# Expert stage of a decoder kernel: a unit's down products among the next unit's column blocks

## What was changed

The down products of unit m - 1 are issued in unit m: token tile j after column block j. Their operands must live longer, so the gated rows `hh`, `hl` become a ring of 7 blocks instead of 4, and `dhl` gets two sets. The memory for this comes from the split gate and up weights, which have one set now: as soon as block j of unit m is done, its columns of all four buffers are filled for unit m + 1, on ScalarE and GpSimd in pieces of 2 x 128 columns, two pieces per block on each; TensorE waits for the pieces of its block alone. `xs` has two buffers instead of three. `turn(m + 1)`, its copies and `low_rows` move behind block 2. VectorE evicts tile j of unit m - 1 between the product and the low half of block j. SP loads rows for unit m + 2 and then weights, and stores the result of unit m - 1 behind them. The last unit's down products stand alone at the end. The first gather moves from block 1 to block 2 of unit 9.

```diff
+    RING = 2 * FT - 1
-        gh, gl, uh, ul = ([r.sb(f"{n}{u}", [P, DH, F], F32R) for u in range(2)] for n in ("gh", "gl", "uh", "ul"))
+        gh, gl, uh, ul = (r.sb(n, [P, DH, F], F32R) for n in ("gh", "gl", "uh", "ul"))
+        dhl = [r.sb(f"dhl{u}", [P, FT, 2, D], F32R) for u in range(2)]
-        dhl = r.sb("dhl", [P, FT, 2, D], F32R)
+        x2 = r.sb("x2", [P, T, D])
-        hh, hl = (r.sb(n, [P, FT, S], F32R) for n in ("hh", "hl"))
+        hh, hl = (r.sb(n, [P, RING, S], F32R) for n in ("hh", "hl"))
-        xs = [r.sb(f"xs{j}", [P, T, D]) for j in range(3)]
-        x2 = r.sb("x2", [P, T, D])
+        xs = [r.sb(f"xs{u}", [P, T, D]) for u in range(2)]
...
-        def projection(m, i):
-
-            raw, high, low = ((wg, gh, gl), (wu, uh, ul))[i // DH]
-            return [of[m % 2][:, i % DH, :] for of in (raw, high, low)]
+        def block_of(j):
+
+            return slice(j * P, (j + 1) * P)
+
+        def projection(m, j, i):
+
+            raw, high, low = ((wg, gh, gl), (wu, uh, ul))[i]
+            return raw[m % 2][:, :, block_of(j)], high[:, :, block_of(j)], low[:, :, block_of(j)]
...
             part = slice(2 * i, 2 * i + 2)
-            return wd[m % 2][:, part, :], dhl[:, part, 0, :], dhl[:, part, 1, :]
+            return wd[m % 2][:, part, :], dhl[m % 2][:, part, 0, :], dhl[m % 2][:, part, 1, :]
...
         @block.sync
         def _(sp):
             def load(m):
-                sp.dma_start(xs[m % 3][:, :, :], tok(a["buf"][m * S:(m + 1) * S, :])).then_inc(ld[m % 3], 16)
-
-            for m in range(3):
+                sp.dma_start(xs[m % 2][:, :, :], tok(a["buf"][m * S:(m + 1) * S, :])).then_inc(ld[m % 2], 16)
+
+            for m in range(2):
...
+            def store(m):
+                sp.wait_ge(out_up, T * (m + 1))
+                sp.dma_start(tok(a["results"][m * S:(m + 1) * S, :]), out[m % 2][:, :, :]).then_inc(st[m % 2], 16)
+
             for m in range(NU):
                 if m + 2 < NU:
+                    sp.wait_ge(t_up, m + 1)
+                    load(m + 2)
                     sp.wait_ge(dl_up, 2 * m + 2)
-                    sp.wait_ge(gul_up, 2 * DH * (m + 1))
+                    sp.wait_ge(gul_up, 2 * FT * (m + 1))
                     sp.wait_ge(xl_up, DH * (m + 1))
                     k.load_expert(sp, a, m + 2, w_ld[m % 2])
-                sp.wait_ge(out_up, T * (m + 1))
-                sp.dma_start(tok(a["results"][m * S:(m + 1) * S, :]), out[m % 2][:, :, :]).then_inc(st[m % 2], 16)
-                if m + 3 < NU:
-                    load(m + 3)
-                if m == NU - 4:
+                if m == NU - 3:
                     sp.wait_ge(xl_up, DH * (NU - 2))
                     k.load_norm(sp, a, NU - 1, n_ld)
+                if m >= 1:
+                    store(m - 1)
+            store(NU - 1)
             sp.dma_start(k.cT0[:, :, :], a["ctxT"][0].rearrange("(h p) s -> p h s", p=P)).then_inc(k.cT0_ld, 16)
...
-            def low_projection(m, i):
-                raw, high, low = projection(m, i)
-                pool.wait_ge(guh_up, 2 * DH * m + i + 1)
-                pool.tensor_tensor(low, raw, high.bitcast(F32), ALU.subtract).then_inc(gul_up, 1)
+            def low_projections(m, j):
+                for i in range(2):
+                    raw, high, low = projection(m, j, i)
+                    pool.wait_ge(guh_up, 2 * (FT * m + j) + i + 1)
+                    pool.tensor_tensor(low, raw, high.bitcast(F32), ALU.subtract).then_inc(gul_up, 1)
...
+            for j in range(FT):
+                low_projections(0, j)
...
             for m in range(NU):
                 for j in range(FT):
-                    if m + 1 < NU and j < FT - 1:
-                        low_projection(m + 1, j)
+                    if m + 1 < NU:
+                        low_projections(m + 1, j)
                     if j < 2:
                         low_descent(m, j)
-                    elif j == 2 and m + 1 < NU:
-                        low_projection(m + 1, 3)
-                    if m == 9 and j == 1:
+                    if m == 9 and j == 2:
...
-            def high_projection(m, i):
-                raw, high, _ = projection(m, i)
+            def high_projections(m, j):
                 wait(act, w_ld[m % 2], 64 * (m // 2) - 16 * (m == NU - 1))
-                wait(act, gu_up, FT * (m - 1))
-                act.activation(high, raw, ACT.Copy).then_inc(guh_up, 1)
+                wait(act, gu_up, FT * (m - 1) + j + 1)
+                for i in range(2):
+                    raw, high, _ = projection(m, j, i)
+                    act.activation(high, raw, ACT.Copy).then_inc(guh_up, 1)
...
                 raw, high, _ = descent(m, i)
-                wait(act, d_up, T * m)
+                wait(act, d_up, T * (m - 1))
                 act.activation(high, raw, ACT.Copy).then_inc(dh_up, 1)
 
-            def high_hidden(m, j):
-                n = FT * m + j
+            def high_hidden(n):
                 act.wait_ge(hid_up, n + 1)
-                wait(act, d_up, T * m)
-                act.activation(hh[:, j, :], hid[n % 2][:, :], ACT.Copy).then_inc(hh_up, 1)
+                if n >= RING:
+                    act.wait_ge(d_up, T * ((n - RING) // FT + 1))
+                act.activation(hh[:, n % RING, :], hid[n % 2][:, :], ACT.Copy).then_inc(hh_up, 1)
...
-                    if m + 1 < NU and j < FT - 1:
-                        high_projection(m + 1, j)
-                    high_hidden(m, j)
+                    if m + 1 < NU:
+                        high_projections(m + 1, j)
+                    high_hidden(n)
                     if j < 2:
                         high_descent(m, j)
-                    elif j == 2 and m + 1 < NU:
-                        high_projection(m + 1, 3)
+                    if j == 2 and m < NU - 2:
+                        turn(m + 1)
...
-                if m < NU - 2:
-                    turn(m + 1)
...
+            def evict(m, t):
+                dve.wait_ge(d_up, T * m + t + 1)
+                wait(dve, st[m % 2], 16 * (m // 2))
+                dve.tensor_reduce(out[m % 2][:, t, :], ps_d[:, t % 2, :, :].rearrange("p i n -> p n i"), AX.X, ALU.add).then_inc(out_up, 1)
+
...
                     n = FT * m + j
                     dve.wait_ge(gelu_up, n + 1)
                     dve.tensor_tensor(hid[n % 2][:, :], hid[n % 2][:, :], ps_u[j % 2][:, :], ALU.mult).then_inc(hid_up, 1)
+                    if m >= 1:
+                        evict(m - 1, j)
                     dve.wait_ge(hh_up, n + 1)
-                    dve.tensor_tensor(hl[:, j, :], hid[n % 2][:, :], hh[:, j, :].bitcast(F32), ALU.subtract).then_inc(hl_up, 1)
+                    dve.tensor_tensor(hl[:, n % RING, :], hid[n % 2][:, :], hh[:, n % RING, :].bitcast(F32), ALU.subtract).then_inc(hl_up, 1)
+                    if j == 2 and m < NU - 2:
+                        low_rows(m + 1)
...
-                if m < NU - 2:
-                    low_rows(m + 1)
-                for t in range(T):
-                    if (m, t) == (NU - 1, 2):
-                        back()
-                    dve.wait_ge(d_up, T * m + t + 1)
-                    wait(dve, st[m % 2], 16 * (m // 2))
-                    dve.tensor_reduce(out[m % 2][:, t, :], ps_d[:, t % 2, :, :].rearrange("p i n -> p n i"), AX.X, ALU.add).then_inc(out_up, 1)
+            evict(NU - 1, 0)
+            evict(NU - 1, 1)
+            back()
+            evict(NU - 1, 2)
+            evict(NU - 1, 3)
...
-                pe.wait_ge(ld[m % 3], 16 * (m // 3 + 1))
+                pe.wait_ge(ld[m % 2], 16 * (m // 2 + 1))
...
-            def down(m, t, js):
-                if js[0] == 0:
-                    wait(pe, out_up, T * m + t - 1)
-                for j in js:
-                    pe.wait_ge(hl_up, FT * m + j + 1)
-                    if j % 2 == 0:
-                        pe.wait_ge(dl_up, 2 * m + j // 2 + 1)
-                    pe.matmul(ps_d[:, t % 2, :, :].rearrange("p i n -> p (i n)"), hh[:, j, t * P:(t + 1) * P],
-                              dhl[:, j, :, :].rearrange("p i n -> p (i n)"), start=(j == 0), stop=False)
-                    ins = pe.matmul(ps_d[:, t % 2, 1, :], hl[:, j, t * P:(t + 1) * P], dhl[:, j, 0, :], start=False, stop=(j == FT - 1))
-                if js[-1] == FT - 1:
-                    ins.then_inc(d_up, 1)
+            def down(m, t):
+                pe.wait_ge(hl_up, FT * (m + 1))
+                pe.wait_ge(dl_up, 2 * m + 2)
+                wait(pe, out_up, T * m + t - 1)
+                for j in range(FT):
+                    n = (FT * m + j) % RING
+                    pe.matmul(ps_d[:, t % 2, :, :].rearrange("p i n -> p (i n)"), hh[:, n, t * P:(t + 1) * P],
+                              dhl[m % 2][:, j, :, :].rearrange("p i n -> p (i n)"), start=(j == 0), stop=False)
+                    ins = pe.matmul(ps_d[:, t % 2, 1, :], hl[:, n, t * P:(t + 1) * P], dhl[m % 2][:, j, 0, :], start=False, stop=(j == FT - 1))
```

(56 more changed lines are left out.)

2 lines of the change are left out of this document (1 added, 1 removed).

## What the kernel has to compute

```python
h = _rms(buf, norm_w[:, None, :])
gate = jax.nn.gelu(jnp.einsum('ech,ehf->ecf', h, Wg), approximate=False)
up = jnp.einsum('ech,ehf->ecf', h, Wu)
buf_out = jnp.einsum('ecf,efh->ech', gate * up, Wd) + buf
```

## The kernel as it stood

| | |
|---|---|
| median of 3 runs | 1904.15 us (1902.89 to 1904.51) |
| the profiled execution | 1904.91 us |
| its span, first to last instruction | 1903.1 us |
| mean granted TensorE clock | 0.973 |
| TensorE busy | 1719.8 us, 90% |
| VectorE, ScalarE, GpSimd busy | 1378.3, 1077.2, 777.1 us |
| expert stage, first column block to last eviction | 989.8 to 1331.1 us |

### Its profile

One profiled execution on the slowest core, in us unless ns is written; L12 is line 12 of the kernel. 1 busy time (PEld: TensorE's weight loads), 2 busy tenths in 40 slices (PEclk: granted clock), 3 DMA queues, 4 the chain that ended last, 5 costly groups with the idle time before them and its releaser, 6 DMA issues. The chain is left out here.

```text
span 1903.1 us, 27375 instructions
## 1 busy us (share of the span) xinstructions
PE 1719.8 (90%) x8629; PEld 1084.7 (57%) x8629; DVE 1378.3 (72%) x3081; ACT 1077.2 (57%) x2760; POOL 777.1 (41%) x917
## 2 busy tenths in 40 slices
PE   7999978899998989999879899788669999999997
PEld 5565634455555555554457677677455666566553
DVE  2686589899999999998516655665567888886665
ACT  4335689999999999997234354344322333233220
POOL 2000055655766766676334345442533223312100
PEclk9999989999999999999999999999879999999999
DMA  6248841112223222223654344330421201200000
GB/s 221 75 158 280 274 120 49 58 56 79 78 65 94 72 73 85 72 81 100 229 187 144 111 133 156 121 115 20 154 84 39 72 23 50 50 16 13 12 12 23
DMA packets 164080, 183.38 MB, mean 96 GB/s; under 512 B 19652, under 2 KB 143803, under 8 KB 162912
## 3 DMA queue, kind: packets, MB, share of 16 engines
q1 hardware_dynamic: 157792, 165.46, 27.6%
q0 software_dynamic: 6144, 16.18, 2.8%
HBM read 119.01 MB, written 63.18 MB: 96 GB/s over the span
## 5 line engine op out<-in xcount | busy, mean ns | idle before, releaser
L933 POOL TENSOR_SCALAR xa_probs<-xa_probs,xa_small 128x512 f32<-128x512 f32 x512 | 345.7, 691 | 212.6 <-DVE xa_small L1097 212.6
L1006 ACT ACTIVATE xa_probs<-xa_ps_s,xa_small 128x512 f32<-128x512 f32 x512 | 363.0, 751 | 15.7 <-DVE xa_small L1103 14.7
L1103 DVE TENSOR_REDUCE xa_small<-xa_ps_s 128x2 f32<-128x1024 f32 x256 | 309.1, 1208 | 20.4 <-PE xa_ps_s L1383 20.0
L1396 PE MATMUL xa_ps_t<-xa_ident,xa_probs 128*128 128x128 f32 x2048 | 303.6, 283 | 11.4 <-DVE upper L763 4.0
L1396 PEld LDWEIGHTS xa_ps_t<-xa_ident,xa_probs 128*128 128x128 f32 x2048 | 229.6, 142 | 140.5 <-issue 28.8
L2808 PE MATMUL ta_ps_e<-late,ta_x5T 128*128 128x512 f32 x512 | 235.8, 594 | 1.4 <-DVE ta_acc L2531 1.4
L1383 PE MATMUL xa_ps_s<-xa_k,xa_q 96*128 96x512 bf16 x496 | 151.4, 387 | 42.5 <-ACT xa_probs L1006 42.0
L2531 DVE SCALAR_TENSOR_TENSOR ta_acc<-ta_ps_e,ta_gate,ta_acc 128x256 f32<-128x256 f32 x256 | 123.5, 482 | 67.3 <-PE ta_ps_e L2808 61.1
L2808 PEld LDWEIGHTS ta_ps_e<-late,ta_x5T 128*128 128x128 f32 x512 | 93.9, 189 | 96.8 <-issue 83.3
L765 ACT ACTIVATE late<-xa_ps_t 128x512 f32<-128x512 f32 x228 | 142.2, 661 | 5.1 <-PE xa_ps_t L1396 4.9
L1006 ACT ACTIVATION_READ_ACCUMULATOR xa_probs<-xa_ps_s,xa_small 128x1 f32 x512 | 138.0, 269 | 0.0
(11 more groups left out here) (439 smaller groups left out, 3732.5 us busy)
## 6 DMA issues: line engine op xcount, KB each, us to landing
scratch_qk_parts<-front_w_all SPq DMA_DIRECT2D x16, 768.0 KB, 5.8
xa_q<-scratch_qk_parts SPq DMA_DIRECT2D x186, 64.0 KB
xa_k<-scratch_qk_parts SPq DMA_DIRECT2D x186, 64.0 KB
scratch_buf<-late SPq DMA_DIRECT2D x8, 1024.0 KB, 5.4
early<-in_L_ffn_Wg SPq DMA_DIRECT2D x16, 512.0 KB, 4.1
early<-in_L_ffn_Wu SPq DMA_DIRECT2D x16, 512.0 KB, 5.1
early<-in_L_ffn_Wd SPq DMA_DIRECT2D x16, 512.0 KB, 5.4
ex_xs<-scratch_buf SPq DMA_DIRECT2D x16, 512.0 KB, 4.8
```

Source lines behind the costliest of these rows:

```text
L933: ins = pool.tensor_scalar(probs[n % NP][:, t, :], probs[n % NP][:, t, :], rinv[n % 2][:, t:t + 1], 1.0, ALU.mult, ALU.mult)
L1006: ins = act.activation(probs[n % NP][:, t, :], ps_s[j][:, t % 2, :], ACT.Exp, bias=nmax[n % 2][:, t:t + 1], accum_out=rsum[n % 2][:, t:t + 1])
L1103: dve.tensor_reduce(nmax[n % 2][:, 2 * j:2 * j + 2], ps_s[j][:, :, :], AX.X, ALU.max, negate=True).then_inc(max_up, 1)
L1396: ins = pe.transpose(ps_t[t % 2][:, i * P:(i + 1) * P], probs[m % NP][:, i, t * P:(t + 1) * P], ident[:, :])
```

## Forecast, written ahead of the run

TensorE's own instruction order was taken to bound the stage. Units 1 to 13 save 45.8 us, unit 0 5.8, the ends add 3.7: 47.9 us less than 1904.91, so 1857.0, median 1856; 8-in-10 range 1850 to 1871.

## On the chip

Run time went down by 2.2%.

The changed kernel takes 1860.68 us (median of 4 runs, 1859.96 to 1861.33), the kernel before beside it 1903.52 us; the ratio is 0.9777 (95% interval 0.9760 to 0.9794). The profiled execution took 1860.61 us (span 1858.8), 44.3 us less than the one of before; the forecast said 47.9 less. The expert stage, first block to last eviction, went from 341.3 us to 296.8 (988.00 to 1284.80).

The account below looks back on a forecast made before the run.

Parts of the forecast that it names:

- What bounds: Expert stage: bound by TensorE's own instruction order, not another engine's throughput; units of 20.93 us against 17.34 at full rate.
- The slowest hand-off: Last block of a unit: its low half, wanted by the first down 4.13 us later, keeps 0.7 us of cover.
- the price of 0.1 us in each unit for each 0.1 us beyond it: Unit border: with the cover gone, each 0.1 us late would cost 1.3 us over 13 units.
- Units 1 to 13: Thirteen units of the expert stage: 17.4 us each instead of 20.93, saving 45.8 us in all.
- the rows of the next unit: Behind block 2: copies and low halves done by 4.5 us, about 6 with combination work, before block 0 at 6.33.
- mean of 20.93: Time per unit before the change: 272.04 us over 13 units, from which the saving was reckoned.
- VectorE beside GpSimd: Low half in every block: might wait for GpSimd pieces on the shared port; nothing lost, or 0.3 to 1.5 us per unit.
- granted 0.86, which stays: Unit 0's blocks: 12.6 us, partly at 1.2 GHz, within a unit of 14.6 us; gain 5.8 us.
- Ends: Units 14 and 15 also take unit 13's downs: 5.7 more, 2.6 less for stalls, 0.6 for a wait; 3.7 us more.
- the margin of 2.1 us: Weight load: its last part lands at 18.6 us, ScalarE wants it at 20.7; expected cost nothing.
- The ring's wait: Block 3's high half waits 1.6 us for the previous unit's downs and ends at 2.25; nothing behind it is pressed.
- Hand-offs: Rival, chance 0.17: late low half, rows or weight pieces at unit borders cost 0.3 to 1.5 us per unit, 1860 to 1875.

Follow-up runs that it names:

- the kernel with three operations: Changed kernel plus three extra VectorE operations ahead of block 3's eviction, for the tiles of units 0 to 13: 1874.29 us, ratio 0.9835.
- `combine(0)` early: Changed kernel with early context transfer, 12 filling matmuls, and VectorE's first route-combination part in unit 8 instead of 10: 1849.97 us, ratio 0.9704.
- the kernel with pieces twice: Changed kernel with each GpSimd gate and up piece computed twice from unit 2's weights on: 1873.50 us, ratio 0.9824.
- thrice: Changed kernel with each GpSimd gate and up piece computed three times from unit 2's weights on: 1928.54 us, ratio 1.0116.

## Review

### Why the prediction was right, and where it was not

**What bounds.** TensorE's order of instructions did: in units 5 to 9 it is now busy 87.37 of 87.37 us, and putting the downs back alone gives back all the time. The slowest hand-off was the one named, with 0.98 us of cover instead of 0.7, and the price of 0.1 us in each unit for each 0.1 us beyond it was a little low (0.95 us a unit for 0.8, by the kernel with three operations).

**Units 1 to 13.** 229.09 us against 13 x 17.4 = 226.2. The step that failed: the rows of the next unit in the units with `combine`, "about 6, still inside". In unit 10 VectorE's timeline reads

```profile
1169.88 2.47 DVE L1886 TENSOR_TENSOR ex_hl<-ex_hid,ex_hh 128x512 fp32r<-128x512 f32 x1
1172.27 4.30 DVE L1797 TENSOR_SCALAR ex_z<-ex_x,route_s 128x256 f32<-128x256 f32 x4
1176.50 0.68 DVE L1882 TENSOR_TENSOR ex_hid<-ex_hid,ex_ps_u 128x512 f32<-128x512 f32 x1
...
1178.48 1.40 DVE L1869 SCALAR_TENSOR_TENSOR ex_xl<-ex_ps_t,nw,ex_xh 128x512 fp32r<-128x512 f32 x2
```

The forecast had added one combine part to an undisturbed chain; here a low half and the part both ran long beside GpSimd's backlog from the gathers, which it had reckoned only as late pieces. Unit 10 took 19.16 us, 1.7 too many; `combine(0)` early took them away. The other 1.2 us are 0.07 us per unit and two restarts. That the mean of 20.93 hid two kinds of units did no harm to the sum, but it hid where the gain is.

**VectorE beside GpSimd.** Of the operations that VectorE does for every block in the kernel with pieces twice, the evictions (from PSUM) take 0.675 to 0.693 us throughout and the products (one operand from PSUM) 0.668 to 0.690; the low half, the one that reads both operands from SBUF, takes 0.681 to 12.657. The Trainium skill, page "SBUF — State Buffer", section "Who interferes with whom", says that a VectorE instruction with two inputs in SBUF contends with a GpSimd instruction that reads SBUF, and that the lock on the shared pair is exclusive. The trace agrees on which operations wait. The forecast had taken from the same section of the Trainium skill that the loser waits for a whole instruction, which the section says of VectorE's two-port modes; here the low half waited for 16 in a row. The forecast's worst case, two pieces and 1.5 us per unit, was too mild in kind, and too severe for ordinary units, where GpSimd is idle 45% of the time.

**Unit 0.** 15.42 us instead of 14.6. The term "granted 0.86, which stays" was mis-sized: it was 0.80 in this execution, and 1.00 with 12.91 us in another of the same kernel.

**Ends.** From unit 15's turn to the last eviction 52.29 us, against 1282.27 to 1329.79 and its two evictions in the earlier trace rows plus the 3.7 of the forecast, 52.5. Units 1 to 13 (2.9 us too many), unit 0 (0.8) and the ends (0.2 too few) make up 3.5 of the 3.6 us by which the saving fell short.

**Pieces, weights, ring.** Pieces at 0.756 and 0.41 us against 0.72 and 0.39. ScalarE waited once for weights, 0.9 us, so the margin of 2.1 us was used up in one unit; the slack behind a late load is a little more than the block turn of the forecast (8.46 us late cost 3.3). The ring's wait costs nothing, as its removal shows.

**The rivals.** Hand-offs: one border in 13 instead of each. GpSimd as the bound: the price was about right (some 2.4 us a piece, forecast 1922, measured 1928.5), though by a straight line between the runs with pieces twice (1.7 us, 1873.5) and thrice the kernel would reach the time of before at about 2.1 us, an estimate, since the units of the gathers pay first. The way was another than the one named: TensorE waited more for VectorE's rows than for the pieces.

### What to carry to other kernels

Before averaging a loop's period, list its iterations: the gain of a new order may sit in the few that carry extra work. Where an iteration ends on several hand-offs, cover all of them in one change: here covering one of the two alone brought nothing. Then price the cover that is left by adding delay until it breaks. On an in-order engine a wait that has slack for its own result holds up all that stands behind it.

### What was not expected of the hardware

A VectorE operation on two SBUF operands stood for 12.66 us behind a GpSimd queue without gaps, not just behind one instruction. With stalls of 2.3 us and more in each unit stretches at 1.2 GHz came back (granted clock 0.95 over 276 us), with one of 0.7 us a unit none did; in the kernel before, units 2 and 3 had three stalls of 0.7 to 1.3 us each, and the down phase of unit 2 ran at 0.84, that of unit 3 at 1.00. And the same kernel's first unit ran at 1.2 GHz for 6.8 us in one execution and not at all in another, after the same idle time; what decides this stays open.
